# First stage of a graph attention kernel: first rows in two transfers, later rows normalised by GpSimd, biases folded later

## The edit

The first 512 rows of x come in two transfers of 256 rows, each with its own statistics, rstd and normalisation. The rows of the other three groups are normalised by GpSimd right after their rstd, and no longer by ScalarE, so the bias nbias1 is gone. The biases are folded behind the first four v products, in bank 6 instead of bank 3, and their copies to SBUF and the waits on them move behind these products as well. Both groups of spare transposes between the weights and the first v product (8 and 6) are taken out. VectorE takes the statistics of group 1 around the first relu, and those of later groups one step further on. The first tile's scores wait for 22 of the 24 products (NP * NCH - KC); the wait for the last two q products stands before the second tile. The declarations (a semaphore x_more for the second half, no nbias1 and no nbias_ready) are left out of the diff.

```diff
...
@@ -367,8 +366,15 @@
         def _(sp):
 
             for g in range(NCH):
-                sp.dma_start(x_sb[:, TPC * g:TPC * (g + 1)],
-                             x[g * CH:(g + 1) * CH, :].rearrange("(t p) d -> p t d", p=P)).then_inc(x_in[g], 16)
+                if g == 0:
+
+                    for half, landed in ((0, x_in[0]), (1, x_more)):
+                        sp.dma_start(x_sb[:, 2 * half:2 * half + 2],
+                                     x[2 * half * P:2 * (half + 1) * P, :].rearrange("(t p) d -> p t d", p=P)
+                                     ).then_inc(landed, 16)
+                else:
+                    sp.dma_start(x_sb[:, TPC * g:TPC * (g + 1)],
+                                 x[g * CH:(g + 1) * CH, :].rearrange("(t p) d -> p t d", p=P)).then_inc(x_in[g], 16)
                 if g == 0:
                     for n, (w, landed) in enumerate(((wqT, wq_in), (wkT, wk_in))):
                         sp.dma_start(wqkv[:, n], w.rearrange("(c p) d -> p c d", p=P)).then_inc(landed, 16)
@@ -481,10 +487,18 @@
             pool.affine_select(out=ident[:], in_=ident[:], compare_op=ALU.not_equal, fill=1.0,
                                base=0, pattern=[[-1, P]], channel_multiplier=1).then_inc(const_ready, 1)
 
-            for g in range(NCH):
-                gs = slice(TPC * g, TPC * (g + 1))
-                pool.wait_ge(ln1_veps, g + 1)
-                pool.tensor_tensor(rstd1[:, gs], veps[:, gs], neg_half[:, gs], ALU.pow).then_inc(ln1_rstd, 1)
+            def row_rstd(n, ts):
+                pool.wait_ge(ln1_veps, n + 1)
+                pool.tensor_tensor(rstd1[:, ts], veps[:, ts], neg_half[:, ts], ALU.pow).then_inc(ln1_rstd, 1)
+
+            row_rstd(0, slice(0, 2))
+            row_rstd(1, slice(2, TPC))
+            for g in range(1, NCH):
+                row_rstd(g + 1, slice(TPC * g, TPC * (g + 1)))
+                pool.wait_ge(ln1_rstd, g + 2)
+                for t in range(TPC * g, TPC * (g + 1)):
+                    pool.tensor_scalar(hn_all[:, t], x_sb[:, t], mv1[:, t, 0:1], rstd1[:, t:t + 1],
+                                       ALU.subtract, ALU.mult).then_inc(hn_rest_ready, 1)
 
             def copy_q(k, b):
                 pool.tensor_copy(qcur[:, b], qhl[:, :, tile_cols(k)]).then_inc(qcur_ready, 1)
@@ -576,12 +590,6 @@
         @block.scalar
         def _(act):
 
-            def normalise_head(g):
-                act.wait_ge(nbias_ready, g)
-                for t in range(TPC * g, TPC * (g + 1)):
-                    act.activation(hn_all[:, t], x_sb[:, t], ACT.Identity, bias=nbias1[:, t:t + 1],
-                                   scale=rstd1[:, t:t + 1]).then_inc(hn_rest_ready, 1)
-
             act.wait_ge(nat_filled, 1)
             act.activation(wq_nat[:], bank[0].rearrange("p (c d) -> p c d", c=KC), ACT.Copy).then_inc(nat_ready, 1)
             act.wait_ge(nat_filled, 2)
@@ -613,17 +621,17 @@
             act.wait_ge(wqk_done, 1)
             act.activation(wqk_hl[:, 0:KC], bank[7].rearrange("p (c d) -> p c d", c=KC), ACT.Copy, scale=1.0 / 32
                            ).then_inc(wqk_headed, 1)
-            act.wait_ge(shift_done, 1)
-            act.activation(qbias[:], bank[3][:, 0:KC], ACT.Copy, scale=1.0 / 32).then_inc(qbias_ready, 1)
-            act.activation(qk_const[:], bank[3][:, KC:KC + 1], ACT.Copy, scale=1.0 / 16).then_inc(qk_const_ready, 1)
-            normalise_head(1)
-            act.wait_ge(qbias_ready, 1)
             for m in range(NP * NCH):
+                if m == TPC:
+                    act.wait_ge(qbias_ready, 1)
                 proj_head(m)
+                if m == TPC - 1:
+                    act.wait_ge(shift_done, 1)
+                    act.activation(qbias[:], bank[6][:, KC:2 * KC], ACT.Copy, scale=1.0 / 32).then_inc(qbias_ready, 1)
+                    act.activation(qk_const[:], bank[6][:, 2 * KC:2 * KC + 1], ACT.Copy, scale=1.0 / 16
+                                   ).then_inc(qk_const_ready, 1)
                 if m % NP == TPC - 1 and m // NP + 1 < NCH:
                     relu_head(m // NP + 1)
-                if m % NP == NP - 1 and m // NP + 2 < NCH:
-                    normalise_head(m // NP + 2)
 
 
             def probs(k, b):
@@ -881,10 +889,10 @@
             def fold_biases():
                 for e in range(KC):
                     for a in range(KC):
-                        pe.matmul(bank[3][:, e:e + 1], wk_nat[:, a, e * P:(e + 1) * P], vec[:, BQ, a:a + 1],
+                        pe.matmul(bank[6][:, KC + e:KC + e + 1], wk_nat[:, a, e * P:(e + 1) * P], vec[:, BQ, a:a + 1],
                                   start=(a == 0), stop=(a == KC - 1))
                 for a in range(KC):
-                    last = pe.matmul(bank[3][:, KC:KC + 1], vec[:, BK, a:a + 1].broadcast_to([P, P]),
+                    last = pe.matmul(bank[6][:, 2 * KC:2 * KC + 1], vec[:, BK, a:a + 1].broadcast_to([P, P]),
                                      vec[:, BQ, a:a + 1], start=(a == 0), stop=(a == KC - 1))
                 last.then_inc(shift_done, 1)
 
@@ -893,11 +901,8 @@
             transpose_weight(0, wq_in)
             transpose_weight(1, wk_in)
             fold_key_bias()
-            keep_warm(8, bank[2])
             transpose_h(0)
             fold_weights()
-            fold_biases()
-            keep_warm(6, bank[2])
             pe.wait_ge(w_split, 1)
             pe.wait_ge(wc_split, 1)
             for m in range(NP * NCH):
@@ -905,10 +910,10 @@
                 dst = bank[PROJ_BANKS[m % 6]]
                 if m % NP == 0:
                     pe.wait_ge(hT_split, KC * (g + 1))
-                if m == 3:
+                if m == TPC:
+
                     pe.wait_ge(qbias_ready, 1)
                     pe.wait_ge(qk_const_ready, 1)
-                if m == TPC:
                     pe.wait_ge(wqk_split, 1)
                 if m == 2 * NP:
                     pe.wait_ge(heads_in, 16 * 3 * H)
@@ -926,10 +931,13 @@
                             h, w = khl[:, KC * a + c, j * P:(j + 1) * P], wv_hl[:, KC * z + c]
                             last = pe.matmul(dst[:, 0:D + 2], h, w, start=(n == c == 0), stop=(n == 2 and c == KC - 1))
                 last.then_inc(proj_done, 1)
+                if m == TPC - 1:
+                    fold_biases()
                 if m % NP == TPC - 1 and g + 1 < NCH:
                     transpose_h(g + 1)
 
-            pe.wait_ge(proj_split, NP * NCH)
+
+            pe.wait_ge(proj_split, NP * NCH - KC)
 
 
             def scores(k, b, chunks):
@@ -1004,6 +1012,7 @@
                     project_w(k - 2)
 
             tile_b(0, 0, attended=False, norm=False)
+            pe.wait_ge(proj_split, NP * NCH)
             tile_b(1, 1, norm=False)
             tile_b(2, 0)
             tile_b(3, 1)
@@ -1243,20 +1252,21 @@
         @block.vector
         def _(dve):
 
-            def row_stats(g):
-                gs = slice(TPC * g, TPC * (g + 1))
-                dve.wait_ge(x_in[g], 16)
-                for t in range(TPC * g, TPC * (g + 1)):
+            def row_stats(ts):
+                for t in ts:
                     dve.bn_stats(bnst[:, 0, t], x_sb[:, t]).then_inc(ln1_stats, 1)
-                for t in range(TPC * g, TPC * (g + 1)):
+
+            def row_veps1(ts):
+                for t in ts:
                     dve.wait_ge(ln1_stats, t + 1)
                     dve.bn_aggr(mv1[:, t], bnst[:, 0, t]).then_inc(ln1_mv, 1)
-                dve.wait_ge(ln1_mv, TPC * (g + 1))
-                dve.tensor_scalar(veps[:, gs], mv1[:, gs, 1], LN_EPS, None, ALU.add).then_inc(ln1_veps, 1)
-
-            def normalise_rows(g):
-                dve.wait_ge(ln1_rstd, g + 1)
-                for t in range(TPC * g, TPC * (g + 1)):
+                dve.wait_ge(ln1_mv, ts[-1] + 1)
+                cs = slice(ts[0], ts[-1] + 1)
+                dve.tensor_scalar(veps[:, cs], mv1[:, cs, 1], LN_EPS, None, ALU.add).then_inc(ln1_veps, 1)
+
+            def normalise_rows(n, ts):
+                dve.wait_ge(ln1_rstd, n + 1)
+                for t in ts:
                     dve.tensor_scalar(hn_all[:, t], x_sb[:, t], mv1[:, t, 0:1], rstd1[:, t:t + 1],
                                       ALU.subtract, ALU.mult).then_inc(hn_all_ready, 1)
 
@@ -1281,14 +1291,14 @@
                     dve.tensor_tensor(vhl[:, nv, 1], src[:, 0:D + 2], vhl[:, nv, 0].bitcast(F32),
                                       ALU.subtract).then_inc(proj_split, 1)
 
-            def normalise_bias(g):
-                gs = slice(TPC * g, TPC * (g + 1))
-                dve.wait_ge(ln1_rstd, g + 1)
-                dve.scalar_tensor_tensor(nbias1[:, gs], mv1[:, gs, 0], -1.0, rstd1[:, gs], ALU.mult, ALU.mult
-                                         ).then_inc(nbias_ready, 1)
-
-            row_stats(0)
-            normalise_rows(0)
+            dve.wait_ge(x_in[0], 16)
+            row_stats((0, 1))
+            row_veps1((0, 1))
+            dve.wait_ge(x_more, 16)
+            row_stats((2, 3))
```

(21 more changed lines are left out.)

## What the kernel has to compute

```python
h = relu(layernorm(x))                       # x: 2048 x 256
q = h @ Wq.T + bq;  k = h @ Wk.T + bk;  v = h @ Wv.T + bv
a = q @ k.T / 16 + adj + adj                 # 2048 x 2048
x = x + softmax(a) @ v                       # then the second, graph layer with 4 heads
```

## Where the time went without the edit

| | before |
|---|---|
| median of 3 runs | 735.25 us |
| profiled execution: time, span | 734.01 us, 732.2 us |
| busy in the span: TensorE / VectorE / ScalarE / GpSimd | 687.2 / 564.9 / 440.1 / 175.0 us |
| the first 46 us alone: TensorE / VectorE / ScalarE / GpSimd | 40.18 / 28.32 / 24.98 / 15.89 us |
| granted clock of TensorE in the first 46 us | 1.00 |

### Profiler output for the unedited kernel

One profiled execution on the slowest core, in us unless ns is written; L12 is line 12 of the kernel. 1 busy time (PEld: TensorE's weight loads), 2 busy tenths in 40 slices (PEclk: granted clock), 3 DMA queues, 4 the chain that ended last, 5 costly groups with the idle time before them and its releaser, 6 DMA issues.

```text
span 732.2 us, 17980 instructions
## 1 busy us (share of the span) xinstructions
PE 687.2 (94%) x7160; PEld 605.7 (83%) x7160; DVE 564.9 (77%) x949; ACT 440.1 (60%) x570; POOL 175.0 (24%) x184
## 2 busy tenths in 40 slices
PE   8999999999999967999999999999999999999995
PEld 7878888888888866887888788888886699999994
DVE  4868887888888779999999999999986834333335
ACT  4733434434334489999999999999994312111212
POOL 1600010010000046444444454445420000000000
PEclk9999999999999998999999999999999999999999
DMA  6106353453443323787777777777789099999973
GB/s 216 73 1 230 137 206 118 151 192 115 164 179 115 144 115 137 294 318 296 315 299 311 305 312 299 311 309 296 288 316 426 17 411 426 424 427 428 428 320 116
DMA packets 30665, 182.76 MB, mean 250 GB/s; under 512 B 3600, under 2 KB 9104, under 8 KB 9104
## 3 DMA queue, kind: packets, MB, share of 16 engines
q1 hardware_dynamic: 30608, 181.95, 63.1%
HBM read 100.15 MB, written 81.79 MB: 248 GB/s over the span
## 4 chain that ended last, share of the span: by engine, by line
PE 43%; issue 24%; ACT 16%; DVE 15%; POOL 1%; DMA 1%; DVEq 0%; POOLq 0%; ACTq 0%
PE banks L968 12%; PE banks L941 11%; PE banks L1063 7%; ACT eb L711 7%; DVE att L1479 5%; PE banks L950 4%; ACT eb_more L711 3%; DVE eb L1470 3%; PE banks L1076 2%; ACT att L719 2%; ACT eb L706 2%; DVE eb_more L1470 1%; PE banks L1135 1%; PE banks L927 1%; PE banks L982 1%
## 5 line engine op out<-in xcount | busy, mean ns | idle before, releaser
L1076 PE MATMUL banks<-att,xw 128*64 128x128 f32 x2048 | 125.7, 276 | 0.0
L1076 PEld LDWEIGHTS banks<-att,xw 128*64 128x64 f32 x2048 | 110.5, 137 | 10.4 <-issue 9.7
L1479 DVE COPY att<-banks 128x1536 f32<-128x1536 f32 (+1 forms) x64 | 109.7, 1714 | 4.6 <-PE banks L1063 4.6
L1063 PE MATMUL banks<-ident,eb 128*128 128x128 f32 x704 | 93.7, 284 | 20.3 <-ACT eb L711 17.7
L1190 PE MATMUL banks<-ring,emb 128*64 128x128 f32 x1920 | 108.5, 273 | 0.0
L1063 PEld LDWEIGHTS banks<-ident,eb 128*128 128x128 f32 x704 | 78.1, 144 | 35.2 <-ACT eb L711 22.3
L1190 PEld LDWEIGHTS banks<-ring,emb 128*64 128x64 f32 x1920 | 104.6, 137 | 1.8
L1470 DVE CUSTOM_DVE_ANT_0 eb<-eb,adjt 128x2048 f32<-128x2048 f32 x43 | 104.3, 2427 | 0.3 <-POOL eb L535 0.3
L968 PE MATMUL banks<-vhl,att_hl 128*128 128x512 f32 (+1 forms) x512 | 101.9, 346 | 0.6 <-ACT att_hl L638 0.6
L638 ACT ACTIVATE att_hl<-banks 128x512 fp32r<-128x512 f32 x64 | 38.3, 600 | 97.2 <-PE banks L950 95.9
L941 PE MATMUL banks<-khl,qcur 128*128 128x512 f32 x384 | 95.2, 397 | 1.6 <-DVE qhl L1276 1.6
(11 more groups left out here) (161 smaller groups left out, 938.7 us busy)
## 6 DMA issues: line engine op xcount, KB each, us to landing
att_dram<-att SPq DMA_DIRECT2D x60, 1024.0 KB, 5.0
ring<-att_dram SPq DMA_DIRECT2D x30, 2048.0 KB, 17.9
adjt<-in_adj SPq DMA_DIRECT2D x16, 1024.0 KB, 6.7
adjm_dram<-msk SPq DMA_DIRECT2D x16, 1024.0 KB, 4.8
adjt<-adjm_dram SPq DMA_DIRECT2D x16, 1024.0 KB, 7.0
x_sb<-in_x SPq DMA_DIRECT2D x4, 512.0 KB, 5.5
out<-ob SPq DMA_DIRECT2D x8, 256.0 KB, 2.4
wqkv<-in_wqT SPq DMA_DIRECT2D x1, 256.0 KB, 4.0
```

What stands on the lines that cost most here:

```text
L1063: last = pe.transpose(bank[n][:, t * P:(t + 1) * P], slot(m, h)[:, j * P:(j + 1) * P], ident[:])
L1076: last = pe.matmul(bank[4 + KC * b + c][m * E:(m + 1) * E, 0:P], xw[:, j, h * E:(h + 1) * E], att[:, h, j * P:(j + 1) * P], start=(j == 0) ...
L1479: dve.tensor_copy(att[:, h, first * CH:].rearrange("p (b n) -> p b n", b=NCH - first), banks0123[:, first:]).then_inc(attB, 1)
```

## Forecast, written ahead of the run

The prediction took TensorE to bound the first stage, busy for 40 of the first 46 us. Its terms, 1.1 + 1.2 + 1.5 - 0.5 = 3.3 us, gave 732.0 us, range 730.6 to 733.8.

## Measured

Run time stayed within half a per cent, up by 0.46%.

The changed kernel took 739.14 us (median of 6 runs, 737.20 to 739.60) against 735.06 us before (6 runs, 734.84 to 736.01): a ratio of 1.0046, 95% interval 1.0034 to 1.0058. It is 4.1 us slower. The profiled execution took 739.38 us; its span is 737.5 us, against 732.2 before.

A forecast was written before the change was run, and what follows sets the result against it.

The forecast's parts named there:

- A gain of 3.3 us: First stage: 1.1 from earlier q products, 1.2 and 1.5 from two shorter waits, less 0.5 for last group's statistics.
- The step that failed: Later row groups: GpSimd normalises a tile in 0.3 to 0.4 us, a group under 1.6, ready ahead of the transposes.
- strongest way to a slower kernel: Before the first products: without 14 spare transposes TensorE pauses, its clock falls, 738 us; slower by over 0.2%: chance 0.04.
- The terms that held: First stage: v products start near 11.3 instead of 13.62 us, q products 1.1 us early, waits of 1.18 and 1.56 shrink.
- one that held only in part: From the scores to the kernel's end: nearly all of the 3.3 us should reach the end.

## Review

### Why the prediction was wrong

**The main cause.** A gain of 3.3 us, to 732.0, was forecast; the kernel lost 4.1 us, to 739.14. It lost them to one instruction form: GpSimd's normalisation with a mean and a deviation for each partition takes 1222 ns for a 128x256 tile, 4.88 us for a group of four, and TensorE waits for it. With constants in their place the instruction took 404 ns and the kernel 733.65 us. With the work given to VectorE, and GpSimd's adds to x held back until it was done, the kernel took 733.33 us. Both are faster than the kernel before (735.24 and 734.96 us on the chips of those runs). So this one part turned a gain of about 1.6 us into a loss of 4.1.

**The step that failed.** The prediction said that GpSimd normalises a tile in an estimated 0.3 to 0.4 us, so that a group is ready ahead of the transposes and TensorE does not wait. The estimate divided the 1904 ns of a 128x2048 instruction by eight. That instruction adds and multiplies by two constants; the new one subtracts and multiplies, and reads two values per partition. For the constant form the estimate nearly held (404 ns). For the form in the diff it was three to four times too low (1222 ns). The run with constants replaced the operands and the subtraction together, so which of the two costs the time stays open.

The Trainium skill's page GPSIMD Engine Reference, section 4.1 Engine selection, calls one-input elementwise work on this engine "roughly line-rate". The trace agrees for constants, 1904 ns / 2048 = 0.93 ns an element; for the subtraction with per-partition operands it shows 1222 / 256 = 4.8 ns, a case that the section does not tell apart.

**What it cost in the first stage.** In the changed kernel's trace TensorE waits 2.89 us and 1.35 us for normalised rows, and behind the first wait the two q products take 4.43 us instead of 3.02: 2.89 + 1.35 + 1.41 = 5.65 us. The first scores start at 45.05 us, and at 39.32 with VectorE normalising and the adds held, a difference of 5.73. The sum accounts for nearly all of it.

**The fall of the clock.** The prediction's strongest way to a slower kernel was a falling clock, with 738 us. The clock did fall, to 0.73 on average from 20 to 25 us and to 0.50, the lower of TensorE's levels (1.2 GHz), from 20 to 22. But the reason given was the missing spare transposes, and that was wrong, so that the 738 lies near the measured time is luck. TensorE was busy and its clock at 1.00 up to 15 us without them, and the clock fell after TensorE had stood still for GpSimd. With the 14 spare transposes back the changed kernel took 739.25 us, no better. With GpSimd's normalisation alone added to the kernel before, spare transposes in place, TensorE waited 2.96 us, the q products took 5.01 us, and the kernel took 737.22 us.

The Trainium skill's page TensorE: Matmul & The Clock Gate, section What's actually happening, says that the engine's clock is lowered by default and that activity releases it. The trace agrees: the lower clock follows the idle time. So the wait cost twice here, 2.89 us as idle time and 1.41 us in the products behind it.

**The terms that held, and one that held only in part.** With VectorE normalising and the adds held, the v products start at 11.41 us (11.3 was predicted), the transposes of group 1 follow the folded biases without a wait, and the first scores start at 39.32 (43.45 less 3.3 was predicted, 40.15). In this execution, 730.24 us, the 4.1 us gained at the scores reached the end almost whole: the span is 728.5 us, 3.7 less than before.

The prediction also said that nearly all of the 3.3 us should reach the end. In the medians only about 1.6 did (733.33 and 733.65 us). Part of this may lie in slow starts: in three traces with the change the v products began only at 14.19 to 14.61 us, with GpSimd's constants (733.65 us), with these and the spare transposes (734.88 us), and with VectorE normalising beside GpSimd's adds (739.34 us). In all three TensorE had first waited 0.77 to 1.23 us for the weights' transfer, and their transposes began at 6.13 to 6.60 us, against 5.30 before. But the changed kernel's own trace has such a wait too, 0.70 us, and no slow start. What decides it stays open.

**From the scores to the end.** The changed kernel's trace is 1.60 us behind at the first scores and 5.3 us behind at the end of the span. The transposes into the second layer's attention start 0.20 us further behind (276.85 against 275.05). There the clock stays low for longer: its mean from 275 to 300 us is 0.66, against 0.86 before, and the layer's last normalising transposes start 2.88 us late (557.26 against 554.38). The last output transposes are 3.56 us late (726.86 against 723.30), and the time from there to the end of the span grows from 8.90 to 10.64 us; the output stores take a median of 3.2 us to land, not 2.4. With GpSimd's normalisation alone added to the kernel before, the trace was 3.77 us late at the scores, and its time from the output transposes to the end was 8.88 us. With the constants in the changed kernel (733.65 us), and no wait for GpSimd, it was 10.74. So the growth at the end does not come from GpSimd's slow normalisation. What decides it was not tried and stays open.

### What to carry to other kernels

Cost an operation from a row of the same engine with the same arithmetic and the same kinds of operands, not only the same operation name: an add and a multiply with constants took 404 ns for 128x256 here, a subtraction and a multiply with per-partition values 1222 ns. When an idle engine takes over work, check that its result still comes before the wait it feeds, since here a wait of TensorE (2.89 us) was paid again in slower products (1.41 us). Before giving work to VectorE, look at what GpSimd does on SBUF at the same moment: with VectorE normalising and the adds not held, the last four tiles took 6.05 us beside them, against 1.38 us for the four before, and the kernel took 739.34 us.

### What the runs showed of the hardware

- GpSimd's two-step instruction on 128x256 float32 took 1222 ns as a subtraction and a multiplication with two per-partition operands, and 404 ns as an add and a multiplication with two constants. The slow form varied little (1221 to 1247), also where VectorE was at work beside it.
- VectorE's normalisation of four 128x256 tiles took 1.38 us alone and 6.05 us beside GpSimd's 128x1024 adds, with two of the tiles at 2425 and 2486 ns. One such add takes 2.4 us. With the adds held until afterwards the four took 1.94 us, beside two small copies of GpSimd. The Trainium skill's page SBUF — State Buffer, section SBUF: two separate sides, describes a port pair that the two engines share as an exclusive lock, where the loser blocks for a whole instruction; a tile held up for about one add agrees with it.
- The first 8 transposes of rows took about 1.07 us in some traces and 1.91 to 1.95 in others. In the run with constants (733.65 us) the granted clock reads 1.00 there, although the durations are nearly double; in the run with constants and spare transposes (734.88 us) it reads 0.75 from 10 to 15 us. What sets this was not found; with the constants the v products started 2.9 us later than in the changed kernel's trace (14.29 against 11.42).
